# Placement of weighted sums, row sums and side work between attention score pairs

## The diff under test

Scores go in single pairs, eight a block. Behind pair 0 come products and sums of the five last units of the block before, behind pair 6 those of units 0 to 4, behind pair 12 those of units 5 to 10, products of a run first and then its sums. Side work goes behind pairs 2, 4, 8, 10 and 14, each taking a fifth of the block's plan (3.2 units, 9.6 matmuls where the plan is full). The shorter runs of two units, for stretches without side work, are gone. The ring of PB keeps its 8 buffers. The other engines' side work moves to the same five places through `_segment`.

```diff
--- before.py
+++ after.py
@@ -59,7 +59,10 @@
 
 NPV = 4
 
-SPLIT = 1.0
+PV_AT = {0: range(-5, 0), 6: range(0, 5), 12: range(5, 11)}
+
+WORK_AT = (2, 4, 8, 10, 14)
+SHARE = NTC / len(WORK_AT)
 
 
 ITEMS = []
@@ -182,8 +185,8 @@
 
 def _segment(now):
 
-    u = int(now // NPV) * NPV
-    return u if now - u < SPLIT else u + 2
+    blk = int(now // NTC)
+    return NTC * blk + WORK_AT[min(int((now - NTC * blk) / SHARE), len(WORK_AT) - 1)]
 
 
 
@@ -1262,28 +1265,18 @@
                 wait_read(LAST_START[b])
             other = during()
             now = next(other)
-            for u in range(0, NU + NPV, NPV):
+            for u in range(0, NU + 2, 2):
                 if u < NU:
                     qk(u)
                     qk(u + 1)
-
-                sparse = u < NU and (now is None or now >= u + NPV)
-                if u >= NPV:
-                    for w in range(u - NPV, u - 2 if sparse else u):
-                        pv(w)
-                    for w in range(u - NPV, u - 2 if sparse else u):
-                        sums(w)
+                base = u - u % NTC
+                run = [base + w for w in PV_AT.get(u % NTC, ()) if base + w >= 0]
+                for w in run:
+                    pv(w)
+                for w in run:
+                    sums(w)
                 if u < NU:
-                    while now is not None and now < u + SPLIT:
-                        now = next(other, None)
-                    qk(u + 2)
-                    qk(u + 3)
-                    if sparse and u >= NPV:
-                        pv(u - 2)
-                        pv(u - 1)
-                        sums(u - 2)
-                        sums(u - 1)
-                    while now is not None and now < u + NPV:
+                    while now is not None and _segment(now) <= u:
                         now = next(other, None)
             while now is not None:
                 now = next(other, None)
```

## The computation

```python
# layer: x = layernorm(x + attn(x)); out = layernorm(x + ffn(x)); x is (8, 2048, 1024)
xn = (x - mu) / jnp.sqrt(var + LN_EPS) * gamma
q = xn @ Wq; k, v = jnp.split(xn @ Wkv, 2, axis=-1)          # 16 heads of 64
q = apply_rotary(q, cos, sin) * DHEAD ** (-0.5)
kt = jnp.einsum('bhnd,hde->bhne', apply_rotary(k, cos, sin), W_bilinear)
attn = jax.nn.softmax(jnp.einsum('bhid,bhjd->bhij', q, kt), axis=-1)
attn_out = jnp.einsum('bhij,bhjd->bhid', attn, v) ... @ Wo
# ffn: token shift, then
r = jax.nn.sigmoid(jnp.einsum('btc,dc->btd', xr, W_r))
k_act = jnp.square(jax.nn.relu(jnp.einsum('btc,dc->btd', xk, W_k)))
out = r * jnp.einsum('btc,dc->btd', k_act, W_v)
```

## Where the time went without the edit

| | before |
|---|---|
| median of 3 runs | 990.4 us (990.24 to 991.36) |
| profiled execution, its own time | 990.27 us |
| its span in the profile (slowest core) | 988.7 us |
| TensorE busy | 857.1 us, 87% |
| ScalarE busy | 651.9 us, 66% |
| VectorE busy | 536.5 us, 54% |
| GpSimd busy | 295.5 us, 30% |
| exponentials, 512 of them | 285.5 + 283.9 us |

### Profiler output for the unedited kernel

How to read it: one execution, slowest core, us unless ns; L and a number is a source line. 1 busy time by engine, 2 the same in 40 slices (tenths; PEclk the granted TensorE clock), 3 DMA queues, 4 the chain that set the end, 5 groups by cost and what they waited for, 6 DMA issues and landing times.

```text
span 988.7 us, 20114 instructions; the slowest of 8 cores (981.4 to 988.7 us)
## 1 busy us (share of the span) xinstructions
PE 857.1 (87%) x6183; PEld 343.7 (35%) x6272; DVE 536.5 (54%) x1006; ACT 651.9 (66%) x695; POOL 295.5 (30%) x383
## 2 busy tenths in 40 slices
PE   3889999889998858978999797899989889996694
PEld 2563333223333312333333233333323333332341
DVE  3654556342456553677444466744447773458743
ACT  3551333566876759797888879788897968881212
POOL 5333555200243321143311223430122333122432
PEclk9878888789999979999999999999999999999697
DMA  8892110000031304450405652040474408167102
GB/s 217 265 214 42 33 34 14 13 1 3 11 67 45 77 24 98 103 102 2 73 15 107 138 130 56 1 86 7 102 160 116 89 1 165 30 129 156 36 1 86
DMA packets 24907, 75.33 MB, mean 76 GB/s; under 512 B 5352, under 2 KB 10856, under 8 KB 20072
## 3 DMA queue, kind: packets, MB, share of 16 engines
q0 software_dynamic: 9536, 48.50, 26.2%
q1 hardware_dynamic: 15272, 25.54, 8.2%
HBM read 101.55 MB, written 8.39 MB: 111 GB/s over the span
## 4 chain that ended last, share of the span: by engine, by line
PE 66%; issue 11%; DVE 9%; ACT 8%; POOL 3%; DMA 1%; another core or an unknown queue 1%; DVEq 0%; ACTq 0%; POOLq 0%; SPq 0%
PE psO L1241 10%; ACT PB L738 6%; PE psA L1218 6%; PE psL L1251 5%; PE psB L1218 5%; PE psG L1176 4%; PE psF L1188 4%; PE psG L1115 3%; PE psF L1115 3%; PE psF L1097 2%; PE psB L1115 2%; DVE BNS L766 2%; PE psF L1065 2%; PE psF L1165 2%; PE psG L1065 2%
## 5 line engine op out<-in xcount | busy, mean ns | idle before, releaser
L738 ACT ACTIVATE PB<-psA,CVEC 128x1024 bf16<-128x1024 f32 x256 | 285.5, 1115 | 144.8 <-PE psA L1218 140.3
L738 ACT ACTIVATE PB<-psB,CVEC 128x1024 bf16<-128x1024 f32 x256 | 283.9, 1109 | 0.0
L1241 PE MATMUL psO<-PB,VT 128*64 128x512 bf16 x1024 | 141.8, 394 | 2.2 <-DVE OST L968 1.4
L1218 PE MATMUL psB<-QT,KTT 64*128 64x512 bf16 x512 | 101.6, 389 | 28.8 <-ACT PB L738 28.4
L571 POOL TENSOR_TENSOR EO<-TROT,TROT 128x512 bf16<-128x512 f32 x64 | 79.8, 1268 | 115.6 <-DVE TROT L836 103.3
L642 POOL TENSOR_TENSOR QT<-OST,RSP 128x512 bf16<-128x512 f32 x31 | 43.0, 1386 | 237.8 <-DVE RSP L979 224.8
L1218 PE MATMUL psA<-QT,KTT 64*128 64x512 bf16 x512 | 102.3, 396 | 11.4 <-ACT PB L738 8.6
L1251 PE MATMUL psL<-PB,ONES 128*32 128x256 bf16 x2048 | 83.3, 279 | 0.0
L979 DVE COPY RSP<-RCP 32x256 f32<-32x256 f32 x256 | 75.4, 295 | 8.3
L1241 PEld LDWEIGHTS psO<-PB,VT 128*64 128x64 bf16 x1024 | 47.6, 110 | 64.5 <-issue 42.1
L527 POOL TENSOR_SCALAR RS<-MV 128x1 f32<-128x1 f32 x48 | 16.6, 345 | 166.1 <-DVE MV L776 165.8
(11 more groups left out here) (273 smaller groups left out, 1224.8 us busy)
## 6 DMA issues: line engine op xcount, KB each, us to landing
XTL<-xres POOLq DMA_DIRECT2D x16, 512.0 KB, 14.5
XRES<-xres SPq DMA_DIRECT2D x32, 256.0 KB, 4.7
out<-Y SPq DMA_DIRECT2D x16, 512.0 KB, 2.6
WF<-wr POOLq DMA_DIRECT2D x7, 1024.0 KB, 11.1
WF<-wvf POOLq DMA_DIRECT2D x7, 1024.0 KB, 10.2
WF<-wkf POOLq DMA_DIRECT2D x6, 1024.0 KB, 12.3
WF<-wo POOLq DMA_DIRECT2D x6, 1024.0 KB, 15.2
TAB<-tab SPq DMA_DIRECT2D x4, 1024.0 KB, 15.1
```

What stands on the lines that cost most here:

```text
L738: s.activation(out=PB[u % (2 * NPV)][:], in_=SBANK[u % 2][:], func=AF.Exp, scale=f32(0.125), bias=CVEC[:, blk:blk + 1]).then_inc(f_exp, 1)
L1218: ins = t.matmul(SBANK[u % 2][:, 512 * hh:512 * hh + 512], KTT[64 * hh:64 * hh + 64, 2048 * pr + 128 * kc:2048 * pr + 128 * kc + 128], QT[ ...
L1241: t.matmul(PSO[64 * hh:64 * hh + 64, :], VT[:, lo:lo + 64], PB[u % (2 * NPV)][:, 512 * hh:512 * hh + 512], start=(kc == 0), stop=(kc == NT ...
```

## Expected

The prediction took TensorE to bound attention where side work is dense and ScalarE where the plan has gaps. Its terms summed to +5 to +7 us, less a little for a waiting TensorE catching up: 995 us, range 982 to 1004.

## Timing with the edit

The edit cost 6.2% of the run time.

| | before | after |
|---|---|---|
| median | 990.5 us | 1050.9 us |
| span of the profiled execution, slowest core | 988.7 us | 1048.5 us |
| ratio of the times | | 1.0618, 95% interval 1.0600 to 1.0637 |

A forecast was written before the change was run, and what follows sets the result against it.

The forecast's parts named there:

- the right side: Whole kernel: the change makes it slower, chance 0.59, against faster 0.29 and within 0.2% 0.12.
- thin blocks: Where the plan has gaps: about four blocks' worth, each losing 2.4 us, +10 us in all.
- Five changes of kind fewer, 0.6 us saved a block: TensorE in dense blocks: 19 changes of kind instead of 24, about 0.12 us each, saving 0.6 us a block.
- Unit 13 waits for the sums of unit 5 and costs 0.65 us: Ring of 8 buffers: the exponential of unit 13 waits, delaying unit 15's score; TensorE loses 0.65 us a block.
- 24 dense blocks come out even: Blocks with dense side work: 0.6 us saved against 0.65 us lost in each, so even, or +1 us.
- ScalarE's 138.0 us of waits: Dense side work: ScalarE waits for scores about once in four units, 138.0 us in all, so TensorE bounds attention.
- Four blocks without side work, 2.4 us each: Stretches without side work, bound by ScalarE: longer runs and unit 13's wait cost 2.4 us a block, +10 us.
- the run of five: Stretches without side work: a run outlasts two exponentials (2.2 us) by about 0.6 us, twice a block.
- the wait of unit 13: Stretches without side work: unit 13 waits about 1.2 us, part of the 2.4 us a block.
- In the transposes, 4 us gained: Transposes, about three blocks: four runs of four with work behind them give way to three, -4 us.
- The way to the other side, 983 us: Dense blocks hide unit 13's wait: 24 blocks give 14 us, about 983 us with light stages; chance of faster 0.29.

## Afterwards

### Why the prediction missed

**The outcome.** The change made the kernel 60 us slower (990.5 to 1050.9 us). The forecast was 995 us, with a range up to 1004: the right side, and less than a tenth of the size. The main cause is that products and sums in long runs and side work in five fixed stretches were laid out for blocks full of matmuls, and 13 blocks of another kind bear most of the loss: of 60.6 us in the 32 blocks of attention, the three blocks with query projections lost 19.5 us, the four thin ones, with long stretches without side work, 17.9, the six with transposes and key projections 14.4, the 15 full blocks only 8.3, and the other four 0.5. A kernel that undid three things (the order of VectorE's copies, the long runs where there is no side work, and the buffer wait) took 1.0113 of the time of before instead of 1.0618. By the forecast's own terms, which add up to about +6 us: dense blocks 0 to +1, measured about +28; thin blocks +10, measured +17.9; transposes -4, measured +14.4 with the key projections beside them.

**"Five changes of kind fewer, 0.6 us saved a block."** A change of kind (TensorE going from scores to products, to sums or to full matmuls) cost what was forecast, but the saving did not reach the end. With the buffer wait taken out, by moving unit 5 into the run of products and sums before, a full block took 21.60 us against 21.69 before: 0.1 us saved, not 0.6. Behind a run of five units TensorE is back at the scores before ScalarE has done its two exponentials, and the two scores of the pair lie 0.41 us apart instead of 0.23, twice a block. That explains 0.36 of the missing 0.5 us.

**"Unit 13 waits for the sums of unit 5 and costs 0.65 us."** This is the buffer wait: the ring of exponentials has 8 buffers, so unit 13 needs that of unit 5. Right, in mechanism and in size: with unit 5 moved into the run before, the gap between the scores of units 14 and 15 fell from 0.89 to 0.23 us, and full blocks by 0.55 to 0.6 us. Both halves together: full blocks lost 0.55 us each, where they were forecast to come out even.

**"24 dense blocks come out even."** This is the step that failed most, by some 27 us. It took every block that has side work for a full one bound by TensorE alone, and priced the move of side work to five stretches at nothing. In blocks 3 to 5, those with query projections, the side work behind the scores of units 4 and 5 touches three tiles with two PSUM banks, and VectorE, which empties these banks, was at eight copies for the block before. TensorE waited 3.85 us in the first of them, with the scores behind it, and 13.0 us for this bank over the three blocks (2.9 before). With these copies moved one pair later on VectorE and nothing changed on TensorE, that wait fell to 6.1 us, blocks 3 to 5 fell from 89.0 to 79.3 us and the kernel by about 11 us. The prediction looked only at TensorE and ScalarE, and took ScalarE's 138.0 us of waits for a property of dense blocks: before, a nearly full block had 3.1 us of them, so that by my estimate the 15 full blocks had some 47 us and the others the rest; `_segment` also sets the order of VectorE, and that a bank must come free inside a stretch was not asked.

**"Four blocks without side work, 2.4 us each."** Four blocks was right, and so was the mechanism, but they lost 4.5 us each on average (2.0 to 6.1), 17.9 in all; the term that was mis-sized is the run of five. In block 16, one of the four, its products took 2.34 us and its sums 1.26, against 1.27 and 0.73 in a full block, as the granted clock had fallen to its lower level: 0.79 on the mean of block 16, 1.00 in it before. ScalarE so waited 2.45 and 2.9 us behind its two runs, where 0.6 each were forecast; the wait of unit 13 was 1.28 us, as forecast. With runs of two put back there alone, the kernel took 1.0425 of the time of before, and three of the four blocks took 17.3 to 17.5 us at a clock of 1.00. The Trainium skill says in "TensorE: Matmul & The Clock Gate", section "What's actually happening", that the array's clock is gated down to 1.2 GHz when the array idles. The durations above agree. What the forecast left out: waits can be paid again by the matmuls behind them.

**"In the transposes, 4 us gained."** Wrong in sign: transposes and keys lost 14.4 us over six blocks. The gain was read from TensorE's order in the transposes alone; what stands beside them, the key projections, was not priced. In the change TensorE waits in the key projection for VectorE's mixes (the token-shift inputs XK) with the scores behind it, and then does products of the run of six at the lower clock, twelve matmuls in 2.77 us against 1.49 in a full block, as its timeline shows:

```profile
670.02 0.38 PE L1168 MATMUL psG<-XK,WF 128*128 128x512 bf16 x1 [2.25 <-DVE XK L961]
672.18 0.38 PE L1168 MATMUL psG<-XK,WF 128*128 128x512 bf16 x1 [1.78 <-DVE XK L961]
...
673.09 1.11 ACT L741 ACTIVATE PB<-psA,CVEC 128x1024 bf16<-128x1024 f32 x1 [4.80 <-PE psA L1221]
...
673.29 2.77 PE L1244 MATMUL psO<-PB,VT 128*64 128x512 bf16 x12
```

The kernel before has these waits too, and shorter:

```profile
629.48 0.38 PE L1165 MATMUL psG<-XK,WF 128*128 128x512 bf16 x1 [1.61 <-DVE XK L958]
630.86 0.59 PE L1165 MATMUL psG<-XK,WF 128*128 128x512 bf16 x1 [1.01 <-DVE XK L958]
```

Putting side work back at the old places in these six blocks and in the projection blocks, on top of the other three edits, took the six from 145.4 to 139.4 us (135.5 before), and the whole kernel from 1.0113 to 1.0057 of the time of before. That the place of the work is a part of their loss is shown; which wait inside them carries it is read from the traces, not isolated.

**The way to the other side, 983 us.** This rival needed the buffer wait hidden in full blocks, so that they keep 0.6 us each. Even with the wait gone the 15 full blocks only drew level with before, 319.5 against 319.9 us.

**Not settled.** Block 5 kept 4 us of its loss with the copies moved. Block 7 (25.0 us in the change, 23.0 before) gained from none of the three edits alone; it took 23.9 us with all three, and 23.2 with nothing but the side work at its old places. Blocks 7 and 8 took 27.3 and 26.0 us with the copies moved (25.0 and 22.6 in the change) at clocks of 0.69 and 0.67. No run tells whether that is the edit or the clock's own history in that execution.

### What to carry to other kernels

A schedule that one plan hands to several engines has to be priced stage by stage and engine by engine: count the tiles that one stretch of TensorE touches, against the banks it has, and look at what the emptying engine has in its order just then. Where stages differ in load, a fixed pattern tuned for the fullest one is paid for in the others; cut the trace into equal units of work and compare them one by one before believing in one common cause. And with only two results in store for the next engine, the gaps between feeds must each be near that engine's own time; even spacing mattered more here than the five saved changes of kind (old places with the new runs: 1.8 us a full block).

### What the hardware showed that I had not expected

Shorter waits did not do it everywhere: with runs of two units TensorE waited 0.4 to 0.5 us ahead of seven scores in the same block, and the clock stayed at 1.00. In block 16, which has long stretches without side work, the lower clock is about 3 us of the 5.2 lost (two runs, each 1.1 us longer in the products and 0.4 and 0.5 in the sums).
- Eight copies of 32x256 on VectorE took 4.50 us while GpSimd ran a 128x512 subtraction and addition of 2.53 us, and 2.50 us elsewhere. The Trainium skill's "SBUF — State Buffer", section "SBUF: two separate sides", tells of a port pair that GpSimd and some kinds of VectorE operation hold in turn for a whole instruction. The 2.0 us longer copies agree with that; no run here took GpSimd's work away, so it is not shown as the cause.
- A change of kind on TensorE (scores, products, sums, full matmuls) cost 0.10 to 0.12 us each time (from scores to products 0.55 us for two steps of 0.22). "TensorEngine Tiling (Array Packing)" of the Trainium skill, section "Key Properties", says that a change of tiling mode drains the array; the gaps in these traces agree.
